# Maxima of a weight by 16 whole slices in one buffer instead of 32 half slices in two

**Trace summary.** One profiled execution on the slowest core, in us unless ns is written; L12 is line 12 of the kernel. 1 busy time (PEld: TensorE's weight loads), 2 busy tenths in 40 slices (PEclk: granted clock), 3 DMA queues, 4 the chain that ended last, 5 costly groups with the idle time before them and its releaser, 6 DMA issues.

```text
span 806.1 us, 11950 instructions; the slowest of 8 cores (796.3 to 806.1 us)
## 1 busy us (share of the span) xinstructions
PE 757.2 (94%) x3783; PEld 358.6 (44%) x3859; DVE 455.7 (57%) x679; ACT 246.2 (31%) x312; POOL 36.9 (5%) x74
## 2 busy tenths in 40 slices
PE   1699999999999999969999999999999899999997
PEld 1344444455444444434444454444444344444443
DVE  4630004896568667668667787878834343334443
ACT  3662212457221211112112123344366565100000
POOL 1021000000200010000100000000000003100000
PEclk9999999999999999989999999999999999999999
DMA  8999982730961587834686610213368985999731
GB/s 256 252 171 169 193 191 94 223 118 3 177 136 66 115 174 147 157 117 119 149 220 130 199 38 17 69 41 114 117 213 210 302 250 114 216 229 244 236 131 78
DMA packets 41547, 124.85 MB, mean 155 GB/s; under 512 B 5360, under 2 KB 10608, under 8 KB 37520
## 3 DMA queue, kind: packets, MB, share of 16 engines
q1 hardware_dynamic: 28944, 90.53, 36.1%
q0 software_dynamic: 12544, 33.56, 26.5%
HBM read 142.81 MB, written 14.81 MB: 196 GB/s over the span
## 4 chain that ended last, share of the span: by engine, by line
PE 80%; DMA 10%; DVE 5%; issue 3%; ACT 1%; SPq 1%; DVEq 0%; ACTq 0%; POOLq 0%
PE pm L1178 48%; PE pm L1127 14%; PE pm L1371 14%; DMA WM<-ws 3%; DMA WQ<-wq 2%; DMA od<-QR 2%; DMA xf<-x 2%; PE kvp L1157 2%; DMA WS<-ws 1%; PE pt L1114 1%; DVE XT L800 1%; PE pt L1150 1%; DVE m_E L797 1%; DMA rc<-m_dc 1%; PE pt L1139 1%
## 5 line engine op out<-in xcount | busy, mean ns | idle before, releaser
L1178 PE MATMUL pm<-WR,SX 128*128 128x512 bf16 x498 | 119.9, 379 | 0.7
L1178 PE MATMUL pm<-WR,XT 128*128 128x512 bf16 x502 | 120.0, 379 | 0.6
L1178 PE MATMUL pm<-WT,SX 128*128 128x512 bf16 x501 | 119.5, 379 | 0.8
L1127 PE MATMUL pm<-XT,WQ 128*128 128x512 bf16 x500 | 111.7, 382 | 3.5 <-DVE XT L752 1.5
L549 ACT ACTIVATE m_KSj<-m_Kt,m_decf 128x512 bf16<-128x512 f32 x32 | 23.1, 722 | 197.0 <-DVE m_Kt L797 197.0
L1127 PEld LDWEIGHTS pm<-XT,WQ 128*128 128x128 bf16 x512 | 50.2, 99 | 63.1 <-issue 4.7
L1178 PEld LDWEIGHTS pm<-WR,SX 128*128 128x128 bf16 x512 | 50.0, 98 | 59.6 <-issue 0.4
L1178 PEld LDWEIGHTS pm<-WR,XT 128*128 128x128 bf16 x512 | 49.6, 98 | 59.6 <-issue 1.3
L1178 PEld LDWEIGHTS pm<-WT,SX 128*128 128x128 bf16 x512 | 48.4, 98 | 54.1 <-issue 2.4
L797 DVE TENSOR_TENSOR m_E<-pm,m_E 128x512 f32<-128x512 f32 x56 | 38.5, 688 | 59.6 <-PE pm L1178 59.6
L738 DVE BATCH_NORM_STATS2 m_bst<-xf 128x6 f32<-128x512 f32 x64 | 39.5, 679 | 45.5 <-DMA xf<-x 45.5
(11 more groups left out here) (124 smaller groups left out, 860.3 us busy)
## 6 DMA issues: line engine op xcount, KB each, us to landing
xf<-x SPq DMA_DIRECT2D x16, 1024.0 KB, 8.6
WM<-ws SPq DMA_DIRECT2D x32, 512.0 KB, 5.4
WS<-ws SPq DMA_DIRECT2D x15, 1024.0 KB, 6.7
WQ<-wq POOLq DMA_DIRECT2D x16, 512.0 KB, 18.5
WR<-wk POOLq DMA_DIRECT2D x16, 512.0 KB, 11.3
WR<-wv POOLq DMA_DIRECT2D x16, 512.0 KB, 13.4
m_RB<-rc SPq DMA_DIRECT2D x32, 256.0 KB, 6.5
xres<-xT SPq DMA_DIRECT2D x16, 512.0 KB, 10.6
```

Of the source, the lines that this page charges most:

```text
L1127: m = E.matmul(out=pm[u % 4][:, :], lhsT=WQ[dq][:, kc * 128:(kc + 1) * 128], rhs=XT[:, kc * SEQ + tt * 512:kc * SEQ + (tt + 1) * 512], sta ...
L1178: m = E.matmul(out=bank, lhsT=lhs(k), rhs=rhs(k), start=(first and k == 0), stop=(last and k == 7), skip_group_check=True)
```

**Old kernel.**

| what | number |
|---|---|
| time, median of 3 runs | 811.55 us (810.6 to 813.21) |
| the profiled execution's own time | 807.66 us |
| its span, slowest core (core 4) | 806.1 us |
| spans of cores 0 to 7 | 796.3, 802.8, 797.3, 804.5, 806.1, 800.1, 801.8, 796.4 us |
| TensorE matmul busy, slowest core | 757.2 us (94%) |
| VectorE busy | 455.7 us (57%) |
| the 32 maxima (L793) | 38.7 us, 1210 ns each |
| VectorE idle ahead of them, for `WM<-ws` | 15.6 us |
| load of a half slice `WM<-ws` | 512 KB, median 5.4 us to landing |

**Task.**

```python
xn = layernorm(x)                                  # x: (4, 2048, 2048)
Q, K = relu(xn @ Wq.T + bq) * decay, relu(xn @ Wk.T + bk) * decay
V = xn @ Wv.T + bv                                 # 16 heads of 128
out = (Q @ (K.T @ V)) / (Q @ K.sum() + eps)        # per head
s = out @ Wo.T + bo
xn2 = layernorm(xn) * ln_weight + ln_bias
g = silu((xn2 @ sign(weight).T) * max(abs(weight)) * gamma + beta)
y = x + s * g
```

**Change tried.** A whole slice (128x2048, 1 MB) is loaded into one buffer that takes the place of the two, and its maximum is taken at the early place. The late place is gone. The next slice is loaded when the maximum is done, a block ahead of its use.

```diff
-        WM = [at(f"WM{i}", (128, TOWN), F32, WM_O + 4 * K1 * i) for i in range(2)]
+        WM = at("WM", (128, D), F32, WM_O)
...
-        def maxes(g, b):
+        def max_in(g, b):
 
             if g == 0 and b >= 6:
-                return 2 * b - 12, 2 * b - 11
+                return b - 6
             if 1 <= g < 3 and b:
-                return 4 + 14 * (g - 1) + 2 * (b - 1), 5 + 14 * (g - 1) + 2 * (b - 1)
-            return None, None
+                return 2 + 7 * (g - 1) + b - 1
+            return None
...
             def load_max(i):
 
-                if i >= 2:
-                    E.wait_ge(sem["mx"], i - 1)
+                if i:
+                    E.wait_ge(sem["mx"], i)
                 else:
                     E.wait_ge(sem["xnd"], TT)
-                E.dma_start(out=WM[i % 2][:, :],
-                            in_=ap["ws"][i // 2 * 128:(i // 2 + 1) * 128, i % 2 * TOWN:(i % 2 + 1) * TOWN]
-                            ).then_inc(sem[f"wm{i % 2}_in"], 16)
+                E.dma_start(out=WM[:, :], in_=ap["ws"][i * 128:(i + 1) * 128, :]).then_inc(sem["wm_in"], 16)
...
-                if early is not None and early + 2 < 2 * KC:
-                    load_max(early + 2)
+                if i is not None and i + 1 < KC:
+                    load_max(i + 1)
                 if g:
                     after_pairs(g, b - 1)
-                if late is not None and late + 2 < 2 * KC:
-                    load_max(late + 2)
...
             def absmax(i):
-                E.wait_ge(sem[f"wm{i % 2}_in"], 16 * (i // 2 + 1))
-                E.reduce_max(out=maxg[:, i:i + 1], in_=WM[i % 2][:, :], axis=AX.X,
+                E.wait_ge(sem["wm_in"], 16 * (i + 1))
+                E.reduce_max(out=maxg[:, i:i + 1], in_=WM[:, :], axis=AX.X,
                              apply_absolute_value=True).then_inc(sem["mx"], 1)
...
-                if early_max is not None:
-                    absmax(early_max)
+                if slice_max is not None:
+                    absmax(slice_max)
...
-                if late_max is not None:
-                    absmax(late_max)
                 if b == 6 and g < 3:
                     t_one(g + 1)
```

More of the change, by code:

```diff
@@ L33 @@
 SEMS = (
-    ["c_in", "pos_in", "bk0_in", "bk1_in", "bv_in", "wm0_in", "wm1_in", "qo_in", "wsx_in"]
+    ["c_in", "pos_in", "bk0_in", "bk1_in", "bv_in", "wm_in", "qo_in", "wsx_in"]
     + ["dn_out", "dc_in", "rc_out", "rb0_in", "rb1_in", "rb2_in"]
@@ L131, in build_program @@
             ("ks", (128, 4), F32, 32),
-            ("maxg", (128, 2 * KC + 1), F32, 160), ("s11r", (1, 130), F32, 544), ("s11c", (128, 1), F32, 32),
+            ("maxg", (128, KC + 1), F32, 96), ("s11r", (1, 130), F32, 544), ("s11c", (128, 1), F32, 32),
             ("gsc", (128, KC), F32, 64), ("ones", (1, 128), F32, 512),
@@ L383, in sync_prog @@
             load_max(0)
-            load_max(1)
             for n in range(6, NKV):
                 g, b = divmod(n, NPB)
-                early, late = maxes(g, b)
+                i = max_in(g, b)
                 if g and b == 0:
@@ L959, in vec_prog @@
                 late = n < 4
-                early_max, late_max = maxes(g, b)
+                slice_max = max_in(g, b)
                 early_pair, late_pair = pairs_in(g, b)
@@ L1016, in vec_prog @@
                         E.wait_ge(sem["r12_mm"], h + 1)
-                        E.wait_ge(sem["mx"], 2 * KC)
+                        E.wait_ge(sem["mx"], KC)
                         E.tensor_copy(out=R12B[:, h * 512:(h + 1) * 512], in_=pt[h][:, :]).then_inc(sem["r12_ev"], 1)
@@ L1054, in vec_prog @@
                 if n == 23:
-                    E.wait_ge(sem["mx"], 2 * KC)
-                    E.reduce_max(out=maxg[:, 2 * KC:2 * KC + 1], in_=maxg[:, 0:2 * KC], axis=AX.X
+                    E.wait_ge(sem["mx"], KC)
+                    E.reduce_max(out=maxg[:, KC:KC + 1], in_=maxg[:, 0:KC], axis=AX.X
                                  ).then_inc(sem["mc"], 1)
@@ L1269, in pe_prog @@
                     E.wait_ge(sem["r12_ev"], 2)
-                    E.transpose(out=pt[1][0:1, 0:128], in_=maxg[:, 2 * KC:2 * KC + 1], identity=idf).then_inc(sem["mc_mm"], 1)
+                    E.transpose(out=pt[1][0:1, 0:128], in_=maxg[:, KC:KC + 1], identity=idf).then_inc(sem["mc_mm"], 1)
                 E.wait_ge(sem["s3"], n + 1)
```

**After the run.** Run time stayed within half a per cent, down by 0.46%.

The changed kernel takes 807.34 us against 811.06 us (medians of 20 runs each); the ratio is 0.9954, with a 95% interval of 0.9935 to 0.9973. That is 3.7 us, or 0.46%, faster.

What follows compares the result with a forecast made beforehand. TensorE was taken to set the pace in the blocks touched. Some 5 us back on the slowest core, with core 3 perhaps last at about 802 us, gave 811.55 to 807.5 us, about 4 us less; range 803 to 812.5 us.

Steps and rivals of the forecast that it cites:

- The main cause: Block 6 of group 1: late half slice issued only at 343.77 us, VectorE stands 5.64 us; the change removes this wait.
- The price of the wait: TensorE's wait for `Vxi` on the slowest core: some 5 us of the 6.3 us were to come back.
- Held by a swapped head: SyncE's queue, block 6 of group 1: the late half slice's load waits behind a swapped head, going out at 343.77 us.
- The wait for the larger load at the early place: VectorE waiting for the whole slice: 2 to 5 us expected, mostly hidden by slack ahead of `c12`; 1.61 us before.
- strongest way to a slower kernel: Whole slice landing in 26 us: VectorE stands some 14 us in block 6, about 819 us; any slowdown over 0.3%: chance 0.13.
- The moved 1.2 us of VectorE work: Some 1.2 us of VectorE's work moves from late to early place, where idle time ahead of `c11` and `c12` absorbs it.
- the sum: Slowest core goes from 806.1 to about 801 us; core 3 may end last at about 802 us; time falls about 4 us.

**Why the prediction was right, and what it missed.**

The forecast was 807.5 us, 4 us faster, from one wait that goes away; measured were 807.34 us and a ratio of 0.9954 (0.9935 to 0.9973), 3.7 us faster.

**The main cause is as forecast.** K and V are made in four groups of eight blocks. The kernel before asked for the late half slice of block 6 only after a swapped head's write had landed, since SyncE's queue waits for that write before it goes on: the slice's buffer was free at 331.65 us, the load went out at 343.77 us. VectorE stood 5.64 us for it, `Vxi`, which VectorE writes for TensorE's KV matmuls, came late, and TensorE stood 5.28 us on that core. In the changed kernel the next slice is asked for as soon as the maximum is done; TensorE's wait for `Vxi` fell from 6.3 to 0.5 us on the slowest core and is 0.5 us on all eight, and block 6 takes 13.2 us on all of them, where it had taken up to 21.1 us. That it is the time of the request, not the whole slices, was shown twice: with halves and two buffers kept, but this one load moved ahead of the swapped head, the kernel took 807.41 us, 0.9962 of the time before (0.9943 to 0.9981); with halves kept and both loaded and taken early, 805.28 us, 0.9931 (0.9907 to 0.9955).

**The price of the wait was put too low.** The forecast counted 5 us of idle time back on the slowest core. Block 6 of group 1 took 7.9 us less there than before (21.1 to 13.2 us): TensorE was idle for 6.1 us of it and then ran its next matmuls at a granted clock of 0.50 (1.2 GHz) up to about 358.5 us.

**"Held by a swapped head" needs a correction.** With the whole slice's load moved behind the swap again, the gain stayed (806.66 us, 0.9953, 0.9927 to 0.998). In that order the swap begins earlier, and its write landed in 6.7 us on the slowest core instead of 14.7 us; the slice was asked for 1.5 us after its maximum. The cost in the kernel before came from a swap that was open when the buffer came free, not from the order as such.

**The wait for the larger load at the early place was put too high.** The forecast had 2 to 5 us in block 6, mostly hidden; it was 1.10 us on the slowest core and nothing on the other seven, and TensorE's KV matmuls there waited for nothing. The forecast's strongest way to a slower kernel, about 819 us, took 26 us for the landing of a whole slice; the longest took 16.6 us, about the 16.5 us of the longest half, so that way didn't open.

**The moved 1.2 us of VectorE work cost nothing that shows**, as forecast: with both halves taken early the two groups lose 1.1 us a core on average, against 4.0 us before.

**What the sum left out is a new wait in block 2.** It counted 5 us back on the slowest core, some 801 us, and expected another core at about 802 us to end last; the profiled slowest core showed 808.0 us. In groups 1 and 2 that core loses 7.1 us, where the slowest core before lost 9.7 us; outside them it took 592.7 us against 588.2 us, which the change isn't shown to cause (the cores of the six profiles range from 586.2 to 594.6 us there). Nearly all of the 7.1 us is block 2 of the two groups. TensorE waits 5.3 us for `Vxj`, a sum that VectorE takes of TensorE's results, 3.60 us of that in block 2 of group 1, because VectorE first waits for `RB`, the reciprocals of the attention's denominators. Their small write took 4.3 us with a 1 MB slice under way; with no slice asked for ahead of it, 1.5 us, and the wait was gone on all eight cores. A slice ahead is not enough by itself: in the changed kernel the write landed 0.1 to 0.9 us after the slice on every core, and the wait came only where the slice took 8.6 us or more. The Trainium skill, page "DMA: Bandwidth & Descriptors", section "Queues, rings and completion order", says that a queue's descriptors are consumed in order on each DMA engine; the 4.3 against 1.5 us agree. The write's delay then lets the next group's weights go first: `RB` landed in 12.9 us behind them and 7.2 us ahead of them, and the weights themselves in 10.3 and 14.9 us. The same page of the Trainium skill, section "Issuing engines are not separate DMA queues", says that transfers issued from SyncE and GpSimd run on the same 16 DMA engines; these four times agree.

**The number was nearer than the reasoning.** In the two profiles the new wait takes back most of what the old one gave: 4.0 us lost a core before, 3.3 us after. A price too low and a cost left out worked against each other, so that 4 us forecast and 3.7 us measured lie so close is partly luck. The medians still differ by 3.7 us. The profiled execution of before was a mild one, 3.4 us under its kernel's median, so a usual one may lose more to the old wait; no profile here shows that. Over many executions the mean span of the eight cores was 802.9 us before (26 executions) and 800.4 us after (18, on another occasion). How much the new wait costs in the median isn't settled: the kernel that is freed of it in group 1, by asking for no slice in block 2, took 804.95 us, 0.9934 of the time before (0.9908 to 0.9959), and that interval overlaps with the changed kernel's.

**What to carry to other kernels.**

When a load waits long, look first at when it was asked for, and at what its queue stood waiting for while the buffer was already free; here moving one half-size load ahead of a write-and-wait (0.9962 of the time before) was worth about as much as the whole rearrangement (0.9954). Before a transfer is made larger or earlier, look for the small transfers on the same queue that another engine waits for: a write of 16 KB that landed some 3 us later (4.3 against 1.5 us) let a large prefetch go first. When a wait of TensorE is priced, add what the lower clock behind it costs: 5.28 us of idle time made a block 7.9 us longer. With eight cores whose spans differ by 10 us or more in one execution, read a wait on all of them, and don't set the spans of two single profiles against each other.

**What the runs showed of the hardware.**

A small write landed just after the large load ahead of it on its queue. In the changed kernel the 16 KB of reciprocals were written about 5.6 us behind a slice of 1 MB; over eight cores and two groups they landed 0.1 to 0.9 us after that slice, that is 1.4 to 4.3 us after their own issue.

The order of two requests about 1 us apart went with who waited. In the six profiles, over eight cores and two groups, VectorE waited for `RB` in block 2 in all 24 cases in which the `RB` loads went out 0.8 us or more after the weights' first load, and in none of the 49 in which they went out ahead of it; of the 23 in between it waited in six, for 1.2 to 2.3 us. A write of 256 KB by a swapped head landed in 6.7 us, or in 14.7 us where a half slice and two `RB` loads had been issued just ahead of it.

A long wait of TensorE cost clock besides time. After idle times of 5.28 us (before) and 3.60 us (after) the granted clock was 0.50, 1.2 GHz, in the stretches 351.70 to 358.50 us and 302.70 to 306.00 us, and the blocks were 7.9 and 5.1 us longer than undisturbed ones.
